# Cross attention's key and value projections as three f32r matmuls each, with the context split on GpSimd

**Trace summary.** One profiled execution on the slowest core, in us unless ns is written; L12 is line 12 of the kernel. 1 busy time (PEld: TensorE's weight loads), 2 busy tenths in 40 slices (PEclk: granted clock), 3 DMA queues, 4 the chain that ended last, 5 costly groups with the idle time before them and its releaser, 6 DMA issues.

```text
span 452.1 us, 11453 instructions
## 1 busy us (share of the span) xinstructions
PE 357.0 (79%) x3700; PEld 286.9 (63%) x3700; DVE 298.1 (66%) x1058; ACT 223.8 (50%) x570; POOL 180.1 (40%) x275
## 2 busy tenths in 40 slices
PE   1557788999999999999998998765787677999200
PEld 1446666888887888888887776553675455787100
DVE  3264425678889888888887876655674655777283
ACT  2103354576586677667667666654233123444015
POOL 6211112144555564465435323512234424555462
PEclk9898889999999999999999999897588889999755
DMA  7654444753764654454443212302314623342394
GB/s 181 209 153 137 91 98 134 193 151 110 186 162 117 179 118 127 127 108 124 129 115 87 60 36 49 72 0 75 107 46 169 199 76 101 120 127 90 87 342 150
DMA packets 97482, 55.87 MB, mean 124 GB/s; under 512 B 71055, under 2 KB 90896, under 8 KB 97297
## 3 DMA queue, kind: packets, MB, share of 16 engines
q1 hardware_dynamic: 94016, 46.68, 39.6%
q0 software_dynamic: 3408, 8.46, 5.2%
HBM read 31.82 MB, written 24.22 MB: 124 GB/s over the span
## 4 chain that ended last, share of the span: by engine, by line
PE 40%; issue 24%; POOL 15%; DVE 9%; DMA 8%; ACT 3%; SPq 1%; POOLq 0%; ACTq 0%
PE SS L462 3%; DMA xT_in<-xT_dram 3%; POOL d_rows L1242 2%; PE X L462 2%; PE SS L790 2%; PE X L504 2%; PE SS L463 2%; PE SS L464 2%; POOL wgu_lo L1220 2%; PE SS L765 2%; PE SS L664 2%; PE X L463 2%; DMA d_attn<-attn_g 2%; PE X L544 2%; PE X L464 1%
## 5 line engine op out<-in xcount | busy, mean ns | idle before, releaser
L1286 POOL DMA_INDIRECT d_y<-y_sb,xb x39 | 38.2, 980 | 48.9 <-DVE y_sb L1621 46.8
L953 ACT ACTIVATE arena<-SS 128x512 f32<-128x512 f32 x64 | 34.2, 590 | 29.4 <-PE SS L664 29.4
L1487 DVE TENSOR_REDUCE m_pad<-SS 128x4 f32<-128x512 f32 x64 | 39.7, 683 | 11.9 <-PE SS L589 11.9
L462 PE MATMUL X<-wqkv_hi,xT_hi 128*128 128x512 f32 (+1 forms) x64 | 25.2, 394 | 13.8 <-DVE wqkv_lo L1541 9.2
L946 ACT ACTIVATE ex<-SS 128x512 f32<-128x512 f32 x56 | 28.9, 603 | 8.1 <-PE SS L535 8.1
L1227 POOL TENSOR_TENSOR rstd<-ve,neg_half 128x1 f32<-128x1 f32 x15 | 8.3, 553 | 56.8 <-DVE nm L1429 56.8
L462 PE MATMUL SS<-wgu_hi,xbT_hi 128*128 x58 | 21.5, 370 | 6.7 <-DVE hid L1614 4.6
L1610 DVE SCALAR_TENSOR_TENSOR gt<-th,SS 128x128 f32<-128x128 f32 x29 | 8.3, 287 | 23.9 <-ACT th L1055 23.9
L462 PEld LDWEIGHTS X<-wqkv_hi,xT_hi 128*128 128x128 f32 x64 | 13.5, 212 | 16.2 <-issue 9.2
L1476 DVE TENSOR_SCALAR ex<-ex,ex_top 128x512 f32<-128x512 f32 x52 | 22.2, 486 | 2.4 <-ACT ex L946 2.4
L463 PE MATMUL X<-wqkv_lo,xT_hi 128*128 128x512 f32 (+1 forms) x64 | 23.6, 368 | 0.0
(11 more groups left out here) (279 smaller groups left out, 1137.1 us busy)
## 6 DMA issues: line engine op xcount, KB each, us to landing
d_qkv<-arena SPq DMA_DIRECT2D x16, 512.0 KB, 3.8
arena<-d_qkv SPq DMA_DIRECT2D x16, 512.0 KB, 3.3
xb<-d_rows SPq DMA_DIRECT2D x39, 130.0 KB, 2.1
y_all<-d_y SPq DMA_DIRECT2D x16, 256.0 KB, 6.2
d_rows<-zero_rows SPq DMA_DIRECT2D x8, 260.0 KB
xT_in<-xT_dram SPq DMA_DIRECT2D x16, 128.0 KB, 3.4
x_in<-x_dram SPq DMA_DIRECT2D x16, 128.0 KB, 2.8
ctxT_in<-ctxT_dram SPq DMA_DIRECT2D x16, 128.0 KB, 2.0
```

Source lines behind the costliest of these rows:

```text
L462: nc.tensor.matmul(o, a_hi, w_hi, start=(c == 0), stop=False)
L953: nc.scalar.activation(p_s[:, b], SS[b][:], ACT.Exp, scale=SCALE).then_inc(p_exped, 1)
L1286: nc.gpsimd.indirect_dma_start(d_y, bass.IndirectOffsetOnAxis(ap=xb[n % NXB][:, D:D + 1].bitcast(U32), axis=0), y_sb[n % NY][:], None, bou ...
L1487: nc.vector.tensor_reduce(m_pad[:, b, T8:T8 + 4], SS[b][:].rearrange("p (i s) -> p i s", i=4), AX, ALU.max).then_inc(s_maxed, 1)
```

**Timings so far.**

| what | value |
|---|---|
| time, median of 3 runs | 456.43 us (453.63 to 457.9) |
| the profiled execution | 454.17 us, span 452.1 us |
| TensorE (PE) busy | 357.0 us, 79% of the span |
| VectorE (DVE) busy | 298.1 us, 66% |
| ScalarE (ACT) busy | 223.8 us, 50% |
| GpSimd (POOL) busy | 180.1 us, 40% |
| chain of waits that ended last | PE 40%, issue 24%, POOL 15%, DVE 9%, DMA 8%, ACT 3% |
| cast of the input's high part on GpSimd, L1195 | 16 times, mean 403 ns |

**Computes.**

```python
def proj(x, W, b, L):
    y = x @ W.T + b
    return y.reshape(B, L, NH, HD).transpose(0, 2, 1, 3)
q = _nan_clean(proj(hs, Wq, bq, S))
k = _nan_clean(proj(at, Wk, bk, T))     # at: the context, 16 x 128 x 256
v = _nan_clean(proj(at, Wv, bv, T))
scores = jnp.einsum('bhsd,bhtd->bhst', q, k) / scale
```

**Change tried.** The weights of the two projections are split once, high parts by ScalarE and low parts by VectorE, after step 0. In each step GpSimd splits the context of tile tB, and TensorE computes each product as high by high, high by low and low by high. TensorE and the load of the next context wait for the split.

```diff
@@ kv2_projected (TensorE)
                 for m in range(KC):
                     for c in range(KC):
-                        nc.tensor.matmul(X[2][:, P * m:P * m + P], wk2_sb[:, c, P * m:P * m + P],
-                                         ctxT_in[:, c], start=(c == 0), stop=(c == KC - 1))
+                        split_matmul(X[2][:, P * m:P * m + P], wk2_hi[:, c, P * m:P * m + P],
+                                     wk2_lo[:, c, P * m:P * m + P], ctxT_hi[:, c], ctxT_lo[:, c], c)
                 for c in range(KC):
-                    ins = nc.tensor.matmul(X[2][:, D:2 * D], ctxT_in[:, c], wv2_sb[:, c], start=(c == 0),
-                                           stop=(c == KC - 1))
+                    ins = split_matmul(X[2][:, D:2 * D], ctxT_hi[:, c], ctxT_lo[:, c], wv2_hi[:, c], wv2_lo[:, c], c)
@@ step (TensorE)
-                    pe.wait_ge(ctxT_loaded, 16 * tB + 16)
+                    pe.wait_ge(ctx_split, 2 * tB + 2)
@@ step (DMA queue of SyncE)
-                    sp.wait_ge(kv2_done, tB + 1)
+                    sp.wait_ge(ctx_split, 2 * tB + 2)
                     sp.dma_start(ctxT_in[:], ctxT[tB + 1]).then_inc(ctxT_loaded, 16)
@@ after step 0 (ScalarE)
+            act.wait_ge(l_attw, 16 * 5)
+            copy(wk2_hi[:], wk2_sb[:]).then_inc(w2_hid, 1)
+            copy(wv2_hi[:], wv2_sb[:]).then_inc(w2_hid, 1)
@@ before step 1 (VectorE)
+            for k, (lo, w, hi) in enumerate(((wk2_lo, wk2_sb, wk2_hi), (wv2_lo, wv2_sb, wv2_hi))):
+                dve.wait_ge(w2_hid, k + 1)
+                nc.vector.tensor_tensor(lo[:], w[:], hi[:].bitcast(F32), ALU.subtract).then_inc(w2_lod, 1)
@@ GpSimd, in each step between the copy of qk_g and that of x2s
+            def split_ctx(t):
+                pool.wait_ge(ctxT_loaded, 16 * t + 16)
+                hold(pool, kv2_done, t)
+                nc.gpsimd.tensor_copy(ctxT_hi[:], ctxT_in[:]).then_inc(ctx_split, 1)
+                pool.wait_ge(ctx_split, 2 * t + 1)
+                nc.gpsimd.tensor_tensor(ctxT_lo[:], ctxT_in[:], ctxT_hi[:].bitcast(F32), ALU.subtract
+                                        ).then_inc(ctx_split, 1)
```

More of the change, by code:

```diff
@@ L84, in decoder_layer @@
         wv2_sb = sb("wv2_sb", [P, KC, D])
+        wk2_hi, wv2_hi = (sb(n, [P, KC, D], F32R) for n in ("wk2_hi", "wv2_hi"))
+        wk2_lo, wv2_lo = (sb(n, [P, KC, D], F32R) for n in ("wk2_lo", "wv2_lo"))
         wo2_sb = sb("wo2_sb", [P, KC, D])
@@ L147, in decoder_layer @@
         ctxT_in = sb("ctxT_in", [P, KC, P])
+        ctxT_hi = sb("ctxT_hi", [P, KC, P], F32R)
+        ctxT_lo = sb("ctxT_lo", [P, KC, P], F32R)
         r1 = sb("r1", [P, D])
@@ L290, in decoder_layer @@
         wqkv_hid, wqkv_lod, wgu_hid, wgu_lod = named("wqkv_hid", "wqkv_lod", "wgu_hid", "wgu_lod")
+        w2_hid, w2_lod, ctx_split = named("w2_hid", "w2_lod", "ctx_split")
         xT_split, qk_done, v_done, qk_out, v_out, tqk_done, qTs_out = named(
@@ L748, in _ @@
             step(2)
+            pe.wait_ge(w2_hid, 2)
+            pe.wait_ge(w2_lod, 2)
             step(3)
@@ L1206, in step @@
                                           ).then_inc(qk_rowed, 1)
+                if tB is not None:
+                    split_ctx(tB)
                 if tF is not None:
```

**Outcome.** The kernel now needs 1.3% more time.

With the change the kernel takes 458.31 us (median of 6 runs, 455.45 to 462.9), against 455.21 us for the kernel before in the same runs: a ratio of 1.013, 95% interval 1.007 to 1.019, or about 5.9 us (3.2 to 8.7). The ratio is that of the fast runs alone, while the two medians, 3.1 us apart, are of all six runs each. The profiled execution took 458.0 us, with a span of 456.3.

What follows compares the result with a forecast made beforehand. TensorE was taken to bound the steady stretch; 0.38 us more per tile, about 5 us over thirteen tiles, plus 1 to 2 us for weight splitting and early GpSimd waits, gave 462.5 us, likely between 455 and 472.

Steps and rivals of the forecast that it cites:

- TensorE bounds the steady step: Steady stretch: TensorE is busy 16.19 of 16.20 us per tile step, so lengthening its work shows in the time almost whole.
- a 128x128 weight load sets a floor of 0.11 us: Keys' projection on TensorE: fewer columns don't lower the weight load's floor; twelve matmuls take about 1.33 us.
- the projections take 0.38 us more per tile: Keys' and values' projections on TensorE: 2.03 us against 1.65 per tile, about 5 us over thirteen tiles.
- the sum: Projections per tile: keys' twelve matmuls about 1.33 us plus values' six about 0.7, together 2.03 against 1.65 us.
- splitting the weights at the start, and GpSimd in the early steps: Before step 1, about 1.3 us each on ScalarE and VectorE, partly exposed; early keys may wait tenths for GpSimd; together 1 to 2 us.
- 128 columns at the f32r rate of 0.06 us: Keys' matmuls, faster side: weight loads hide, 0.06 us each; projections about 1.4 us, kernel about 453 us; no chance of its own.
- at the f32 rate of 0.22 us: Keys' matmuls, slow side: f32r at 128 columns as slow per column as f32; kernel about 480 us; no chance of its own.
- The 453 us of the first: Whole kernel's time if weight loads hide and the keys' 128-column matmuls take 0.06 us each, projections about 1.4 us.
- within 1%: Whole kernel: the changed kernel's time lies within 1% of the kernel before; chance 0.28.
- slower: Whole kernel: the changed kernel is slower than the kernel before, beyond the 1% line; chance 0.62.

**Why the prediction was right, and which of its terms were off.**

The main cause of the measured +1.3% is the keys' projection on TensorE: as sums of three f32r matmuls it takes 1.33 us per tile instead of 0.89, because twelve instructions, each with a 128x128 weight load, follow each other at 0.11 us, where plain f32 needed eight. With the keys alone changed a steady step took 16.61 us, against 16.17 before and 16.46 with the whole change, and the kernel was 1.74% slower (1.2 to 2.3%).

- That TensorE bounds the steady step, so that what lengthens its list comes out almost whole: right. The step grew from 16.17 to 16.46 us and TensorE was busy for all but 0.01 us of it. With only the values changed the step was 16.02 us, with the keys alone 16.61; the two differences, -0.15 and +0.44, add to the +0.29 of the change.
- That a 128x128 weight load sets a floor of 0.11 us that fewer columns don't lower: right as to the columns. With the keys' matmuls cut to 64 columns, half of the keys not computed, they stayed 0.11 us apart, and the step stayed at 16.46 us. With the same products arranged as six matmuls of 256 columns, keys coming out transposed, the keys took 0.71 us and the step 15.86. That the load, and not another fixed cost of such a matmul, makes the floor was not tested by itself. The Trainium skill, "TensorE: Matmul & The Clock Gate", section "LDWEIGHTS (loading the stationary operand)", gives a load the time of its columns divided by 1.2 in nanoseconds, by which 128 columns take an estimated 107 ns; the spacing of 0.11 us agrees. The Trainium skill, section "Back-to-back issue gap" of that page, has about 81 ns sustained for matmuls of 128 columns; the f32r matmuls of this case, at full clock, stood 0.11 us apart, and here the measurement decides.
- That the projections take 0.38 us more per tile, about 5 us in all: the size was off, 0.29 us per step. From the keys' first weight load to that of the next transposes the time did grow by 0.41 us (2.06 against 1.65), but the sum stopped at that load, and a load runs ahead of its matmul by a varying time. The first load of these transposes, those of the self attention output, came 0.21 us ahead of its matmul behind plain f32 values and 0.10 us ahead behind f32r values, while from that matmul to the first one behind the transposes it was 0.36 and 0.35 us. So the f32 values had held TensorE 0.11 us longer, against f32r ones, than the sum allowed, and that much more was saved on them. With the values alone changed the load came 0.09 us ahead, with the keys alone changed 0.21 us, so it goes with the values' type. Thirteen steps of 0.29 us are about 3.8 us, not 5. The early steps were not free either: in the profiled executions the step between the second and the third tile's keys grew from 15.20 to 15.51 us.
- That splitting the weights at the start, and GpSimd in the early steps, cost together 1 to 2 us: not borne out. The work had the size forecast, two casts of 0.62 us on ScalarE and two subtractions of 0.68 us on VectorE. But with all of the splitting done and the matmuls left plain f32, the ratio to the kernel before was 0.998, 0.995 to 1.002, that is between 2.1 us less and 0.7 us more, and the steady step was 16.17 us.
- The two rivals of the prediction, 128 columns at the f32r rate of 0.06 us and at the f32 rate of 0.22 us, both fall to the same reading: 0.11 us in every steady step. The 453 us of the first left out the 1 to 2 us for splitting that the forecast itself added.
- The time: 462.5 us was forecast, about 6 us over the kernel before, with 455 to 472 as the range, and 458.31 was measured. The ratio puts it at 5.9 us over the kernel before (3.2 to 8.7), the medians at 3.1, and the steady steps explain about 4. That the ratio comes so near the forecast is in part luck, since the term of the steps was too large and that of the splitting didn't show. The ratio's interval, 0.7 to 1.9% slower, reaches across the line at 1% between "within 1%", which was given a chance of 0.28, and "slower", which was given 0.62. What of the 5.9 us is beyond the steps lies within the interval, and no run gives it a place of its own.

The page's totals would have pointed elsewhere: GpSimd's busy time grew by 16.3 us, three times as much as TensorE's, and its share of the chain of waits rose from 15% to 18%. With that same GpSimd work and plain f32 matmuls the step was the old one and the kernel not measurably slower (ratio 0.998, 0.995 to 1.002).

**What to carry to other kernels.**

Cost a split f32r product by instructions, not by passes: a sum of three brings three weight loads, each instruction worth at least 0.11 us here, and pays only if the moving side is wide enough to cover them. In this kernel, at 256 columns three f32r matmuls (about 0.12 us each) beat the two instructions of an f32 one (0.19 us each), and at 128 columns they lose (three times 0.11 against two times 0.11), so look first which operand should stand still. And measure a changed stretch to a point behind the next group of instructions, since a weight load runs ahead of its matmul by a time that depends on the group in front (0.21 and 0.10 us here).

**What the runs showed of the hardware that was not expected.**

- An f32 matmul of 128 columns, two instructions, passes at the same 0.11 us per instruction as an f32r one: eight took 0.89 us, twelve f32r ones 1.33.
- The first weight load of the transposes stood 0.21 us ahead of its matmul behind plain f32 matmuls of 256 columns and 0.10 us ahead behind f32r ones, while the transposes' own matmuls took the same 0.36 and 0.35 us up to the next group. So the distance between the weight loads of two groups isn't the time of the first group.
